# A transformer block with self and cross attention on eight cores: first tiles of two context key blocks between the first norm's turns, the doubled features written by VectorE

## What was changed

The first of the two matmuls of c00 goes behind the first row's turn, that of c01 behind the second row's turn; of the seven dummies behind these turns one is left. The second matmuls of both blocks stay where the whole blocks were. What the first matmuls read, the first 128 context features of row 0 and 256 columns of the first context weight tile, is loaded ahead of the self weights, under a semaphore of its own, and the load of the context weights is cut to leave it out. The turns take banks 2 and 3, and the projections claim each bank just before its first matmul. The second copy of the last 64 features is written by VectorE in the first norm as in the third, now behind the scaling of the row, with a semaphore of its own.

```diff
--- before.py
+++ after.py
@@ -52,9 +52,9 @@
 
 
 USES = [
-    ("n00", "b6", ""), ("n01", "b7", ""), ("kq0", "b0", ""), ("kq1", "b1", ""), ("kq2", "b2", ""), ("kq3", "b3", ""),
-    ("kq4", "b4", ""), ("v0", "b5", ""), ("ma0a", "Sa", "kq0 kq1"), ("ma0b", "Sb", "kq2 kq3"), ("c00", "b6", "n00"),
-    ("c01", "b7", "n01"), ("mca", "Sa", "ma0a"), ("mcb", "Sb", "ma0b"), ("c02", "b5", "v0"), ("tm00", "b4", "kq4"),
+    ("n00", "b2", ""), ("c00", "b6", ""), ("n01", "b3", ""), ("c01", "b7", ""), ("kq0", "b0", ""), ("kq1", "b1", ""),
+    ("kq2", "b2", "n00"), ("kq3", "b3", "n01"), ("kq4", "b4", ""), ("v0", "b5", ""), ("ma0a", "Sa", "kq0 kq1"),
+    ("ma0b", "Sb", "kq2 kq3"), ("mca", "Sa", "ma0a"), ("mcb", "Sb", "ma0b"), ("c02", "b5", "v0"), ("tm00", "b4", "kq4"),
     ("w00", "b6", "c00"), ("sd0a", "Sa", "mca"), ("sd0b", "Sb", "mcb"), ("w01", "b7", "c01"), ("v1", "b5", "c02"),
     ("se0a", "Sa", "sd0a"), ("se0b", "Sb", "sd0b"), ("pd0", "b4", "tm00"), ("ma1a", "Sa", "se0a"), ("ma1b", "Sb", "se0b"),
     ("pe0", "b6", "w00"), ("ta00", "b7", "w01"), ("tb00", "b5", "v1"), ("c10", "b6", "pe0"), ("tm01", "b4", "pd0"),
@@ -208,6 +208,7 @@
         tick_set, neghalf_set = sem("tick_set"), sem("neghalf_set")
         stats_done, aggr_done, var_done, rstd_done, z_done = (sem(n) for n in (
             "stats_done", "aggr_done", "var_done", "rstd_done", "z_done"))
+        z_doubled, first_loaded = sem("z_doubled"), sem("first_loaded")
         doubled, rounded_done = sem("doubled"), sem("rounded_done")
         rsum_done = sem("rsum_done")
         gelu_done = sem("gelu_done")
@@ -234,17 +235,24 @@
                                      src[128 * kt:128 * kt + r].rearrange("p (s c) -> p s c", s=2)).then_inc(loaded, 16)
 
                 def load_context(b):
-                    sp.dma_start(ctxT[:, b, 0], ctx_t[b, 0:128]).then_inc(ctx_loaded[b], 16)
+                    if b > 0:
+                        sp.dma_start(ctxT[:, b, 0], ctx_t[b, 0:128]).then_inc(ctx_loaded[b], 16)
                     sp.dma_start(ctxT[0:CTX - 128, b, 1], ctx_t[b, 128:CTX]).then_inc(ctx_loaded[b], 16)
 
                 sp.dma_start(xs[0][:, 0], x[0]).then_inc(x_loaded[0], 16)
                 sp.dma_start(eye[:], ident).then_inc(const_loaded, 16)
+
+                sp.dma_start(ctxT[:, 0, 0], ctx_t[0, 0:128]).then_inc(first_loaded, 16)
+                sp.dma_start(wkv_s[:, 0, 0:256], wkv[0:128, 0:256]).then_inc(first_loaded, 16)
                 for kt, r in enumerate(ROWS):
                     sp.dma_start(wkq_s[0:r, kt], wkq[128 * kt:128 * kt + r]).then_inc(wkq_loaded[kt], 16)
                 sp.dma_start(wkq_s[64:128, 2], wkq[256:D]).then_inc(wkq_loaded[2], 16)
                 load_tiles(wvo_s, wvo, D, wvo_loaded)
                 sp.dma_start(wvo_s[64:65, 2, D:2 * D], o1_b).then_inc(wvo_loaded, 16)
-                load_wide(wkv_s, wkv, CTX, wkv_loaded)
+                sp.dma_start(wkv_s[:, 0, 256:D], wkv[0:128, 256:D]).then_inc(wkv_loaded, 16)
+                sp.dma_start(wkv_s[:, 0, TWICE:TWICE + D], wkv[0:128, D:2 * D]).then_inc(wkv_loaded, 16)
+                sp.dma_start(wkv_s[0:CTX - 128, 1].rearrange("p (s c) -> p s c", s=2)[:, :, 0:D],
+                             wkv[128:CTX].rearrange("p (s c) -> p s c", s=2)).then_inc(wkv_loaded, 16)
                 load_tiles(wkv_s[:, :, D:TWICE], wkv[:, 256:D], CTX, wkv_loaded)
                 load_context(0)
                 load_context(1)
@@ -277,11 +285,9 @@
                     use = f"n{n}{b}"
                     pe.wait_ge(z_done, PB * n + b + 1)
                     psum.claim(pe, use)
-                    for kt, r in enumerate((128, 128, 128) if n == 2 else ROWS):
-                        if n == 0 and kt == KT - 1:
-
-                            pe.matmul(ps[64:128, psum.bank(use), kt * N:kt * N + N], z[:, b, 128 * kt:D], eye[0:N, 0:N],
-                                      start=True, stop=True)
+                    for kt, r in enumerate(ROWS if n == 1 else (128, 128, 128)):
+                        if n != 1 and kt == KT - 1:
+                            pe.wait_ge(z_doubled, (PB * n + 2 * b) // 2 + 1)
                         mm = pe.transpose(ps[0:r, psum.bank(use), kt * N:kt * N + N], z[:, b, 128 * kt:128 * kt + r], eye[0:N, 0:N])
                     if (n, b) == (1, 1):
                         pe.wait_ge(b1_loaded, 16)
@@ -300,14 +306,14 @@
 
                 def project_keys_queries(blocks):
 
-                    for i in blocks:
-                        psum.claim(pe, f"kq{i}")
                     for kt, r in enumerate(ROWS):
                         pe.wait_ge(wkq_loaded[kt], (16, 16, 32)[kt])
                         for b in MEMBERS:
                             wait_columns(0, b, kt)
                         for i in blocks:
                             use = f"kq{i}"
+                            if kt == 0:
+                                psum.claim(pe, use)
                             for part, (p, c, m) in enumerate(KQ_BLOCKS[i]):
 
                                 k = slice(0, r) if kt < KT - 1 else (slice(0, 64), slice(64, 128))[(i + part) % 2]
@@ -324,13 +330,16 @@
                                        start=kt == 0, stop=kt == len(rows) - 1)
                     psum.fill(mm, use)
 
-                def context_keys(b, m):
+                def context_keys(b, m, tiles=(0, 1)):
                     use = f"c{b}{m}"
-                    psum.claim(pe, use)
-                    for kt, r in enumerate(CTX_ROWS):
+                    if 0 in tiles:
+                        psum.claim(pe, use)
+                    for kt in tiles:
+                        r = CTX_ROWS[kt]
                         mm = pe.matmul(ps[:, psum.bank(use), 0:J], wkv_s[0:r, kt, 128 * m:128 * m + 128], ctxT[0:r, b, kt],
                                        start=kt == 0, stop=kt == 1)
-                    psum.fill(mm, use)
+                    if 1 in tiles:
+                        psum.fill(mm, use)
 
                 def context_values(b, jt):
                     tokens(f"w{b}{jt}", ctxT[:, b, :, jt * JW:jt * JW + JW], wkv_s, TWICE, CTX_ROWS, JW)
@@ -545,9 +554,11 @@
                 keep_busy(1, 256)
                 pe.wait_ge(const_loaded, 32)
                 norm_turn(0, 0)
-                keep_busy(3, 256)
+                pe.wait_ge(first_loaded, 32)
+                context_keys(0, 0, (0,))
                 norm_turn(0, 1)
-                keep_busy(4, 256)
+                context_keys(0, 1, (0,))
+                keep_busy(1, 256)
                 pe.wait_ge(ones_rows_set, 1)
                 pe.wait_ge(pv_cleared, 1)
                 project_keys_queries(range(5))
@@ -555,10 +566,10 @@
                 pe.wait_ge(zero_rows_set, 4)
                 tokens("v0", member(0), wvo_s, 0, BIASED, N)
                 self_maxima(0)
-                pe.wait_ge(ctx_loaded[0], 32)
-                pe.wait_ge(wkv_loaded, 64)
-                context_keys(0, 0)
-                context_keys(0, 1)
+                pe.wait_ge(ctx_loaded[0], 16)
+                pe.wait_ge(wkv_loaded, 80)
+                context_keys(0, 0, (1,))
+                context_keys(0, 1, (1,))
                 psum.wait_emptied(pe, "kq4")
                 self_maxima_last()
                 context_keys(0, 2)
@@ -834,12 +845,12 @@
 
                 def norm_scale(n, b):
                     dve.wait_ge(rstd_done, PB * n + b + 1)
-                    if n == 2:
-
-                        dve.tensor_scalar(z[:, b, D:TWICE], xs[n][:, b, 256:D], mv[:, b, 0:1], rstd[:, b:b + 1],
-                                          ALU.subtract, ALU.mult)
                     dve.tensor_scalar(z[:, b, 0:D], xs[n][:, b, :], mv[:, b, 0:1], rstd[:, b:b + 1],
                                       ALU.subtract, ALU.mult).then_inc(z_done, 1)
+                    if n != 1:
+
+                        dve.tensor_scalar(z[:, b, D:TWICE], xs[n][:, b, 256:D], mv[:, b, 0:1], rstd[:, b:b + 1],
+                                          ALU.subtract, ALU.mult).then_inc(z_doubled, 1)
 
                 def norm_columns(n, b):
 
```

## The program it belongs to

```python
def _attn(x, ctx, wq, wk, wv, wo, bo, heads):
    q, k, v = split_heads(x @ wq), split_heads(ctx @ wk), split_heads(ctx @ wv)
    a = softmax(einsum('bhid,bhjd->bhij', q, k) * dh ** -0.5)
    return merge_heads(einsum('bhij,bhjd->bhid', a, v)) @ wo + bo

h1 = _ln(x, n1_g, n1_b)
x = _attn(h1, h1, q1, k1, v1, o1_w, o1_b, heads) + x        # self attention
h2 = _ln(x, n2_g, n2_b)
x = _attn(h2, context, q2, k2, v2, o2_w, o2_b, heads) + x   # cross attention
h3 = _ln(x, n3_g, n3_b)
a, g = split(h3 @ ff_w1 + ff_b1, 2)
return (a * gelu(g)) @ ff_w2 + ff_b2 + x
```

## Baseline

| | before |
|---|---|
| time, median of 3 runs | 129.05 us (128.83 to 130.15) |
| the profiled execution's own time | 128.64 us |
| its span on the slowest core | 126.8 us |
| spans of the eight cores | 126.2 to 126.8 us |
| granted TensorE clock | 0.997 to 1.0 on all cores |
| TensorE busy | 121.0 us, 95% of the span |
| VectorE, ScalarE, GpSimd busy | 59.8, 42.2, 8.2 us |
| chain that ended last | PE 52%, issue 35%, DVE 5%, DMA 3%, POOL 2% |

### One profiled run, no edit

How to read it: one execution, slowest core, us unless ns; L and a number is a source line. 1 busy time by engine, 2 the same in 40 slices (tenths; PEclk the granted TensorE clock), 3 DMA queues, 4 the chain that set the end, 5 groups by cost and what they waited for, 6 DMA issues and landing times.

```text
span 126.8 us, 3167 instructions; the slowest of 8 cores (126.2 to 126.8 us)
## 1 busy us (share of the span) xinstructions
PE 121.0 (95%) x1348; PEld 88.3 (70%) x1348; DVE 59.8 (47%) x164; ACT 42.2 (33%) x97; POOL 8.2 (6%) x19
## 2 busy tenths in 40 slices
PE   5989999999999999999999999999999999999990
PEld 1258565658476865678788787688886987878860
DVE  3544247404736519768597875460447220230111
ACT  4030441264244240436666756272311021111010
POOL 0291000000001000100000000030003000000000
DMA  4899993000079998039600000000000000001001
GB/s 109 162 240 267 214 264 72 0 0 5 0 264 299 245 245 192 6 73 259 238 0 5 0 5 5 0 0 5 0 0 0 5 0 0 0 0 50 0 0 45
DMA packets 5631, 10.39 MB, mean 82 GB/s; under 512 B 1132, under 2 KB 4530, under 8 KB 5234
## 3 DMA queue, kind: packets, MB, share of 16 engines
q1 hardware_dynamic: 5346, 10.04, 31.4%
q10 hardware_dynamic: 272, 0.15, 0.4%
HBM read 9.91 MB, written 0.29 MB: 80 GB/s over the span
## 4 chain that ended last, share of the span: by engine, by line
PE 52%; issue 35%; DVE 5%; DMA 3%; POOL 2%; ACT 0%; POOLq 0%; DVEq 0%
PE ps L515 9%; PE ps L323 9%; PE ps L538 8%; PE ps L331 5%; PE ps L314 5%; PE ps L525 3%; DMA x<-in_x 3%; PE ps L385 2%; PE ps L444 2%; PE ps L285 2%; PE ps L498 2%; PE ps L348 2%; DVE mx L887 2%; POOL rstd L1062 1%; DVE stats L829 1%
## 5 line engine op out<-in xcount | busy, mean ns | idle before, releaser
L750 ACT ACTIVATE probs<-ps 125x672 f32<-125x672 f32 (+2 forms) x28 | 18.9, 702 | 17.1 <-PE ps L413 9.1
L887 DVE TENSOR_REDUCE mx<-ps 112x1 f32<-112x375 f32 x40 | 19.5, 541 | 5.5 <-PE ps L394 5.5
L515 PEld LDWEIGHTS ps<-hT,w_s 128*128 128x128 f32 x128 | 17.7, 192 | 1.5 <-issue 0.6
L515 PE MATMUL ps<-hT,w_s 128*128 128x112 f32 (+1 forms) x128 | 18.6, 296 | 0.0
L394 PE MATMUL ps<-k2T,q2T 32*112 32x375 f32 x80 | 15.3, 504 | 0.0
L413 PE MATMUL ps<-q2T,k2T 32*125 32x112 f32 x240 | 14.1, 272 | 0.0
L766 ACT ACTIVATE gl<-ps,b_s 128x112 f32<-128x112 f32 (+1 forms) x16 | 5.2, 374 | 26.7 <-PE ps L525 26.7
L945 DVE SCALAR_TENSOR_TENSOR uT<-ps,b_s,gl 128x112 f32<-128x112 f32 (+1 forms) x16 | 5.1, 357 | 18.9 <-ACT gl L766 18.9
L413 PEld LDWEIGHTS ps<-q2T,k2T 32*125 32x125 f32 x240 | 13.4, 183 | 0.0
L538 PE MATMUL ps<-w_s,uT 128*112 128x320 f32 x40 | 12.2, 444 | 0.0
L1062 POOL TENSOR_TENSOR rstd<-var_eps,neghalf 112x1 f32<-112x1 f32 x6 | 3.5, 576 | 88.6 <-DVE var_eps L833 88.6
(11 more groups left out here) (92 smaller groups left out, 144.1 us busy)
## 6 DMA issues: line engine op xcount, KB each, us to landing
w_s<-in_w SPq DMA_DIRECT2D x1, 2560.0 KB, 14.4
w_s<-in_w SPq DMA_DIRECT2D x1, 1600.0 KB, 9.2
w_s<-in_w SPq DMA_DIRECT2D x2, 640.0 KB, 17.7
wkq_s<-in_wkq SPq DMA_DIRECT2D x2, 320.0 KB, 5.9
wvo_s<-in_wvo SPq DMA_DIRECT2D x1, 640.0 KB
wqo_s<-in_wqo SPq DMA_DIRECT2D x2, 320.0 KB
ctxT<-in_ctx_t SPq DMA_DIRECT2D x2, 187.5 KB, 7.0
wkq_s<-in_wkq SPq DMA_DIRECT2D x2, 160.0 KB, 6.5
```

What stands on the lines that cost most here:

```text
L515: pe.matmul(ps[:, psum.bank(use) + half, j * w:j * w + w], w1_s[:, kt, half * F + 128 * (2 * i + j):half * F + 128 * (2 * i + j) + 128], h ...
L750: psum.empty(act.activation(probs[0:keys, slot_of(name), 2 * half:2 * half + 2, 0:width], ps[0:keys, 2 * half:2 * half + 2, 0:width], ACT. ...
L887: psum.empty(dve.tensor_reduce(mx[:, maxima_of(f"tm1{k // 2}"), r, k % 2:k % 2 + 1], ps[0:N, psum.bank(use), 0:J], AX.X, ALU.max), use)
```

## A guess before measuring

TensorE was taken to bound the kernel nearly everywhere, busy for 95% of the span. The sum was 129.05 - 0.45 (opening) - 0.2 (third norm) = 128.4 us, with a range of 127.6 to 129.2 us.

## On the chip

The kernel now needs 1.1% more time.

| | before | changed |
|---|---|---|
| time, median | 128.96 us | 130.63 us (130.32 to 132.33, 4 runs) |
| ratio, changed to before | | 1.0112 (95% interval 1.0072 to 1.0153) |
| the profiled execution's own time | 128.64 us | 132.33 us |
| spans of the eight cores | 126.2 to 126.8 us | 125.8 to 130.2 us |
| lowest mean granted clock of a core | 0.997 | 0.985 (core 4) |

The kernel became 1.1% slower; 128.4 us was forecast. The profiled execution of the changed kernel is its slowest one: core 6 ended 3.2 us behind the median core (127.0 us); the three others, of 130.32 to 130.84 us, have one to three other cores at a mean clock of 0.984 to 0.987. Slow executions, in which a whole die ran at a lower clock or whose time lies over 1.5% above the kernel's fastest, as the one of 132.33 us does, are left out of all ratios.

What follows compares the result with a forecast made beforehand.

Steps and rivals of the forecast that it cites:

- when the loads land: Opening: two early loads land at about 7 us; each wkq tile about 1.3 us later than before, still ahead of its use.
- the strongest way to the other side: Opening: early loads land near 8.3 us, projections about 1.2 us late, time about 129.6 us; no chance of its own given.
- the maxima of the last heads: After the self maxima: next maxima begin near 20.35 instead of 20.81 us, held by VectorE's two reductions; about 0.45 us gained.
- The opening without late data: Opening: tiles moved in, matmuls and dummies taken out; projections begin near 9.3 us, as before (9.24).
- Scaling first in the third norm: Third norm: scaling before VectorE's doubling releases TensorE's turn about 0.2 us sooner.
- VectorE's doubling: First norm: two added operations of about 0.3 us; the first fits in VectorE's wait for the second rstd.
- the 0.65 of the sum: Whole kernel: 0.45 us from the earlier maxima and 0.2 us from the third norm, taken off 129.05 us.

## Looking back

### Why the prediction was wrong

**The main cause.** The change puts two loads, some 315 KB, in front of the self weights, in a stretch of the opening in which the transfers are the limit (DMA share 0.9 or more from 6 to 18 us on core 4). On the eight cores of the profiled execution the first tile that needs them began at 6.82 to 8.86 us; TensorE, whose program is one fixed order, stood idle for up to 1.92 us ahead of the second row's turn. On core 4 its granted clock was 0.50 to 0.68 in each microsecond from 8 to 12 us, behind the wait; on core 6, the slowest, the record shows no fall, but the matmuls took as long as at half speed well into the projections. From the start of that tile to the end of the projections core 4 took 1.5 us and core 6 2.5 us longer than core 3, which ran at full speed there. The time is that of the slowest of eight cores. Two runs close the case: with the changed order of TensorE, a constant in place of the early data, the loads in their old order and TensorE kept busy in a later idle stretch, the kernel took 128.09 us, ratio 0.9936 (0.9905 to 0.9966) to before; with the same dummies but the early loads and their wait, 130.50 us, ratio 1.0114 (1.0045 to 1.0184). The 2.4 us between them are the price of needing that data early.

**The step that failed: when the loads land.** The prediction took the landing of the first self weight tile, 5.1 us, from one core, put the early loads at about 7 us and found every weight tile "still ahead of its use". The trace of before already had the answer, one core further. Landing of the four self weight loads on core 2, in the kernel before:

```profile
DMA to landing us min/median/max: 4.8/5.6/6.0
```

And on core 4, in the same execution:

```profile
DMA to landing us min/median/max: 6.3/6.7/7.5
```

On both the shortest is that of the first tile, and over the eight cores the first tile landed 4.8 to 6.3 us after its issue at 1.64 us. It was there at 6.4 to 8.0 us, for projections that began at 8.46 to 9.24: 0.7 us of slack on two cores and less than 1.3 us on five, into which the prediction put 1.3 us of further transfers. In the changed kernel that tile came 0.9 to 3.8 us later than on the same core before. The second early load is besides issued at 2.11 us, not at 1.64; it landed after 4.7 to 6.7 us, at 6.8 to 8.8, and this is what TensorE waited for: its projections began at 8.75 to 12.32 us instead of near 9.3.

**Moving the wait does not remove it.** With a constant in place of the early data, so that the tiles waited for nothing, the kernel still took 130.23 us (ratio 1.0091): the projections waited for the first self weight tile instead, until 10.54 us on the worst core, and in three of four executions a clock fell besides; the fourth took 129.65 us. With the loads back in their old order and the same order of TensorE they began at 8.40 to 8.97 us on all cores. The load order by itself, in an otherwise unchanged kernel, cost 0.28% (from none to 0.6%).

**The term that was missing: the clock.** The prediction said that TensorE would idle, and charged nothing for it but the time. It named late loads as the strongest way to the other side, at about 129.6 us, which is where the lateness alone leads: with twelve dummies ahead of the wait, so that the clock mostly held, the kernel took 129.82 us (ratio 1.0067, 1.0007 to 1.0127). The changed kernel has the half clock on top, some 0.6 us by the two ratios (1.0112 against 1.0067); since the intervals overlap and the dummies also cost the early cores a little, the split is rough. The six dummies that the change takes out are not the cause by themselves: the 128.09 us above were measured without them too. In the 38 executions of the kernel before that the experiments were compared with, no core had a mean clock under 0.99; in all four of the changed kernel some core had. The Trainium skill, in "TensorE: Matmul & The Clock Gate", section "Loop structure matters more than you think", gives a long wait for a transfer between matmuls as the pattern in which the clock falls; this trace agrees, with 0.50 behind a wait of 1.53 us on one core, while the clock stayed at 1.00 behind waits of 0.69 to 1.34 us on five others of the same execution.

**The half that hid a second trap.** The prediction expected the maxima of the last heads to begin sooner by 0.45 us, held only by VectorE's two reductions. That was about right: from the projections' start to the first maxima turn the changed kernel needs 13.28 us on cores that wait for nothing in between, and the kernel before 13.61 on such cores and up to 14.09 on those that waited for the context. The gain is 0.33 us; the prediction counted from the end of the context blocks, 20.81, but the maxima began before that on the core it read. The kernel before, core 3:

```profile
20.74 0.66 PE L360 MATMUL ps<-k1T,q1T 32*112 32x112 f32 x16
```

But the 0.88 us of idle time made there are not free either: with the loads in their old order and a constant in those tiles, 7 of 10 executions had a core at a mean clock of 0.983 or 0.984, for 129.23 us in the median, and the one that was profiled shows the fall just there (c02's two matmuls 2.78 instead of 1.53 us); with seven dummies in that stretch none of 10 had, for 128.09.

**What held.** The opening without late data was balanced as forecast: with the loads back in their old order the projections began at 8.40 to 8.97 us, beside 8.46 to 9.24 before. Scaling first in the third norm gave 0.2 us: 103.7 to 103.8 us from the first maxima turn to the end instead of 103.9 to 104.0. VectorE's doubling alone gave a ratio of 0.9997 (0.9927 to 1.0067), so it is not the loss. With both hazards taken away, as far as a constant can stand for early data, the ratio of 0.9936 is a gain of 0.8 us (0.4 to 1.2), against the 0.65 of the sum.

### What to carry to other kernels

Where the transfers are the limit, a load moved to the front delays all that stands behind it: compare its landing with the slack of every later reader, on every core, since the time is that of the slowest one. Early work whose data may come late doesn't belong ahead of a step that others wait for, in an engine that runs in one fixed order. An idle stretch made on TensorE costs more than its length if the clock falls behind it (0.88 us here, and then 1.25 us more for the next two matmuls), so a move of work has to say what fills the place that it left, and dummies that look like waste are taken out last.

### What the runs showed of the hardware

- A short idle stretch was enough to lose the clock, on some cores only. Ahead of the maxima of the last heads three of eight cores fell to 0.50 for some 3 us in one execution, two behind 0.88 us of idle time and one behind two waits of 0.51 and 0.29 us, while others stayed at 1.00 behind the same 0.88 us. The three are those whose first turn still ran slowly, at 0.77 to 0.79 us against 0.48 on the other five, so they had come to full speed last; this is one execution, and no run tested it. In the opening of the changed kernel with dummies in the later stretch, cores that waited 1.57 and 1.67 us fell, and so did one that waited 0.94, while 1.01 and 1.09 us left others at 1.00. The length of the wait alone does not decide it.
- The record of the clock can miss half speed. On core 6 of the changed kernel the windows show 1.00 throughout, yet its first tile took 1.62 us instead of 0.90 and the dummy 0.42 instead of 0.27, as on cores whose record shows 0.50. Its first turn, ahead of the wait, took 0.80 us instead of 0.45, so this core may not have fallen but not yet have risen; that the wait kept it down is argued, not shown. The Trainium skill, in "TensorE: Matmul & The Clock Gate", section "Seeing it yourself", warns that events of the clock are not reliable in each case; this trace agrees, and the durations decide.
- VectorE's small operation on 64 features took 0.31 us for the first row and 0.81 us for the second, always beside GpSimd's 0.80 us memset. The second row's, and that memset, on core 0 of the changed kernel:

```profile
6.43 0.80 POOL L1086 MEMSET wkv_s<- 1x768 f32 x1
6.48 0.81 DVE L852 TENSOR_SCALAR z<-x,mv,rstd 112x64 f32<-112x64 f32 x1
```

It ends 0.06 us behind the memset. The Trainium skill, in "SBUF — State Buffer", section "Who interferes with whom", says that such an operation can hold a pair of ports that VectorE shares with GpSimd, and that the later of the two then blocks until the other is done; this trace agrees, though no run took the memset away. It cost the changed kernel nothing, whose TensorE came to that turn later still, at 7.63 us on this core; with a constant in the early tiles TensorE came sooner and waited 0.31 us for this operation on core 0.
